# A fused attention and ternary feed-forward layer on one core: first keys through another PSUM bank, an early second input, and weight clipping moved from GpSimd to VectorE

### Which function is being tuned?

```
x = x + attention(layernorm(x))      # q, k, v from 32-wide latents; softmax over 512 keys per head
x = x + ffn(layernorm(x))            # relu(x W1q^T + b1) W2q^T + b2
Wq = clip(round(W / (mean|W| + 1e-5)), -1, 1)      # for W1 (1024x256) and W2 (256x1024)
```

### Which lines change?

- In step -2 `G0` writes to bank U (free then) and waits only for `T2` (new semaphore `t2_done`), not for GA; ScalarE's `output_weights(0)` moves behind it.
- Batch 1 is loaded at the start to `x2[0]`, and VectorE takes its statistics at the end of step -2; ScalarE normalises it from there to `xln`.
- From step -1 on, the next input is loaded to `xln` as soon as `gscr` has taken its rows, ahead of G0's keys.
- ScalarE no longer sends half of G1's keys in step -1; SyncE sends all twelve.
- `clip` moves from GpSimd to VectorE, slot 28 of step -1; sums and scales move from slots 14/15 to 20/21; the bias of the attention output moves from step -1 to step 0.
- New slots for the tasks of steps -1 and 0.

```
-FIRST_A = {-1: {0: "G1", 2: "V", 5: "X0", 7: "X1", 10: "K", 16: "G0", 26: "R"},
-           0: {1: "G1", 3: "V", 14: "X0", 16: "X1", 18: "K", 22: "G0", 29: "R"}}
-FIRST_V = {-1: {"G1": (0, 1), "ln stats a": (1, 0), "ln stats b": (1, 1), "K": (11, 1),
-               "G0": (17, 0)},
-           0: {"G1": (1, 1), "ln stats a": (4, 0), "ln stats b": (4, 1), "K": (19, 1),
-               "LT0": (21, 0), "rec0": (22, 0), "back0": (22, 1), "G0": (23, 0), "un0": (24, 0)}}
-FIRST_S = {-1: {"ln a": 4, "ln b": 4}, 0: {"ln a": 11, "ln b": 12}}
+FIRST_A = {-1: {0: "G1", 1: "V", 3: "X0", 5: "X1", 8: "K", 14: "G0", 26: "R"},
+           0: {1: "G1", 6: "V", 9: "X0", 11: "X1", 14: "K", 18: "G0", 29: "R"}}
+FIRST_V = {-1: {"G1": (0, 1), "K": (9, 1), "G0": (15, 0)},
+           0: {"G1": (1, 1), "ln stats a": (4, 0), "ln stats b": (4, 1), "K": (15, 1), "G0": (19, 0), "LT0": (21, 0), "rec0": (22, 0),
+               "back0": (22, 1), "un0": (24, 0)}}
+FIRST_S = {-1: {"ln a": 1, "ln b": 1}, 0: {"ln a": 7, "ln b": 8}}
...
-        SCALE_AT, TURN_AT = 14, 4
+        SCALE_AT, CLIP_AT, TURN_AT = 20, 28, 4
...
+            sp.dma_start(x2[0][:, :, :], x[1].rearrange("(t p) d -> p t d", p=P)).then_inc(x1_in, 16)
             at = loads(w_o)
...
-                        sp.dma_start(xln[:, :, :], x[1].rearrange("(t p) d -> p t d", p=P)).then_inc(x_in, 16)
...
-                    keys(p, 1, s > -1)
+                    keys(p, 1)
...
+                    if -2 < s < NB - 3:
+                        sp.wait_ge(g_sent, (s + 3) * 16)
+                        sp.dma_start(xln[:, :, :], x[s + 3].rearrange("(t p) d -> p t d", p=P)).then_inc(x_in, 16)
...
-                    if -2 < s < NB - 3:
-                        sp.dma_start(xln[:, :, :], x[s + 3].rearrange("(t p) d -> p t d", p=P)).then_inc(x_in, 16)
...
-                    if s == -1 and n == G_AT["pow"]:
-                        clip()
...
+            def clip():
+
+                dve.wait_ge(scale_done, 2)
+                v.tensor_scalar(w1n, w1n, grec[:, 0:1], -1.0, ALU.mult, ALU.max).then_inc(clip_done, 1)
+                for w in w2n:
+                    v.tensor_scalar(w, w, grec[:, 1:2], -1.0, ALU.mult, ALU.max).then_inc(clip_done, 1)
+                dve.wait_ge(clip_done, 1)
+                v.tensor_scalar(w1n, w1n, 1.0, MAGIC, ALU.min, ALU.add).then_inc(clip_done, 1)
+                dve.wait_ge(clip_done, 3)
+                for w in w2n:
+                    v.tensor_scalar(w, w, 1.0, MAGIC, ALU.min, ALU.add).then_inc(clip_done, 1)
...
                         if s == -2 and task == "G0":
                             output_weights(0)
+                            dve.wait_ge(x1_in, 16)
+                            ln_stats(x2[0], 0, 1, range(NT), True)
...
-                wait(pe, ga_free, n)
+                if st.s != -2 or task != "G0":
+                    wait(pe, ga_free, n)
...
-                    mm(GA[:, :], A1[:, c:c + P], T2[:, :], start=True, stop=False)
-                    last = mm(GA[:, :], A2[:, c:c + P], T2[:, :], start=False, stop=True)
+                        pe.wait_ge(t2_done, 1)
+                    c, bk = H + int(task[1]) * P, U if st.s == -2 else GA
+                    mm(bk[:, :], A1[:, c:c + P], T2[:, :], start=True, stop=False)
+                    last = mm(bk[:, :], A2[:, c:c + P], T2[:, :], start=False, stop=True)
```

More of the change, by code:

```diff
@@ L260, in layer_kernel @@
         x_in = sem("x_in")
+        x1_in = sem("x1_in")
         xln_done = sem("xln_done")
@@ L264, in layer_kernel @@
         kh_done = sem("kh_done")
+        t2_done = sem("t2_done")
         gh_done = sem("gh_done")
@@ L493, in step @@
                 if st.sm:
+                    if s == 0:
+                        sp.wait_ge(xln_done, 2)
                     if s == 1:
@@ L542, in norm @@
                                 ALU.mult).then_inc(nm_done[which], 1)
[L544 to L551, removed]
             def step(st):
@@ L677, in step @@
                                     latent_weights()
-                                if task == "K":
+                                if task == "G0":
                                     output_weights(0)
-                                if task == "G0":
                                     first_keys(st, task, 0)
@@ L683, in step @@
                             if s == -1:
-                                if task == "G1":
-                                    first_keys(st, task, 0)
                                 if task == "X1":
@@ L700, in normalize @@
                 act.wait_ge(nm_done[0], s + 3)
+                src = x2[0] if s == -1 else xln
+                if s == -1:
+                    act.wait_ge(g_sent, 16)
                 for t in (2 * i, 2 * i + 1):
-                    last = a.activation(xln[:, t, :], xln[:, t, :], ACT.Identity, bias=nmr[:, 0, t:t + 1],
+                    last = a.activation(xln[:, t, :], src[:, t, :], ACT.Identity, bias=nmr[:, 0, t:t + 1],
                                         scale=rstd[:, 0, t:t + 1])
@@ L751, in act_a_task @@
                                 act.wait_ge(k_first[j], (3 + (j == 0)) * 16)
-                    a.activation(gst[gr][:, 0, :], GA[:, :], ACT.Identity, bias=bG[:, gr:gr + 1]).then_inc(gh_done, 1)
+                    a.activation(gst[gr][:, 0, :], (U if s == -2 else GA)[:, :], ACT.Identity, bias=bG[:, gr:gr + 1]).then_inc(gh_done, 1)
             def act_f_task(st, task, n):
@@ L859, in step @@
                         inner_scales()
-                    if s == -1 and n == 28:
+                    if s == -1 and n == CLIP_AT:
+                        clip()
+                    if s == 0 and n == 4:
                         output_weights(1)
@@ L877, in dve_task @@
                         if task == "ln stats a":
-                            dve.wait_ge(x_in, (s + 3) * 16)
+                            dve.wait_ge(x_in, max(s + 2, 1) * 16)
                             ln_stats(xln, 0, s + 2, (0, 1), False)
@@ L922, in dve_a_task @@
                     v.scalar_tensor_tensor(T2[0:W, :], GA[W:2 * W, :], bkc[W:2 * W, 0:1], T2[W:2 * W, :].bitcast(F32),
-                                           ALU.add, ALU.subtract)
+                                           ALU.add, ALU.subtract).then_inc(t2_done, 1)
                     dve.wait_ge(kh_done, (s + 2) * 3 + 2)
@@ L933, in dve_a_task @@
                     dve.wait_ge(gh_done, (s + 1) * 2 + 2 if gr else (s + 2) * 2 + 1)
-                    v.scalar_tensor_tensor(gst[gr][:, 1, :], GA[:, :], bG[:, gr:gr + 1], gst[gr][:, 0, :].bitcast(F32),
+                    v.scalar_tensor_tensor(gst[gr][:, 1, :], (U if s == -2 else GA)[:, :], bG[:, gr:gr + 1], gst[gr][:, 0, :].bitcast(F32),
                                            ALU.add, ALU.subtract).then_inc(ga_free, 1)
@@ L1044, in inner_weights @@
                 if n % 2 == 0 and 0 <= i < 8:
-                    pe.wait_ge(clip_done, 2 if i < 4 else 6)
+                    pe.wait_ge(clip_done, 4 if i < 4 else 6)
                     wait(pe, turn_done, i)
@@ L1130, in step @@
                         inner_sums()
-                    if s == -1 and n == 28:
+                    if s == 0 and n == 3:
                         pe.wait_ge(scale_done, 1)
@@ L1155, in pe_a_task @@
                         pe.wait_ge(bg_done, 1)
-                    c = H + int(task[1]) * P
-                    mm(GA[:, :], A1[:, c:c + P], T2[:, :], start=True, stop=False)
-                    last = mm(GA[:, :], A2[:, c:c + P], T2[:, :], start=False, stop=True)
+                        pe.wait_ge(t2_done, 1)
+                    c, bk = H + int(task[1]) * P, U if st.s == -2 else GA
+                    mm(bk[:, :], A1[:, c:c + P], T2[:, :], start=True, stop=False)
+                    last = mm(bk[:, :], A2[:, c:c + P], T2[:, :], start=False, stop=True)
                 elif task == "V":
```

### What does the profiler show before the change?

One profiled execution on the slowest core, in us unless ns is written; L12 is line 12 of the kernel. 1 busy time (PEld: TensorE's weight loads), 2 busy tenths in 40 slices (PEclk: granted clock), 3 DMA queues, 4 the chain that ended last, 5 costly groups with the idle time before them and its releaser, 6 DMA issues.

```text
span 911.5 us, 13889 instructions
## 1 busy us (share of the span) xinstructions
PE 844.5 (93%) x4774; PEld 580.7 (64%) x4774; DVE 707.1 (78%) x1350; ACT 511.6 (56%) x921; POOL 678.8 (74%) x603
## 2 busy tenths in 40 slices
PE   6677888999999999999999999999999999999987
PEld 4344444577766667676766666676767666666666
DVE  4576865988889797979888897979788888975454
ACT  4244655665656565565666565655746565546521
POOL 2059785878878787978788787879787787789951
PEclk9767898999999999999999999999999999999999
DMA  6421041303131321313131312313131313110100
GB/s 197 104 60 45 12 117 26 83 23 106 44 107 45 94 58 43 103 25 103 32 105 45 108 44 65 87 32 102 30 102 40 106 45 83 45 47 1 47 24 24
DMA packets 51062, 59.39 MB, mean 65 GB/s; under 512 B 9552, under 2 KB 36496, under 8 KB 50928
## 3 DMA queue, kind: packets, MB, share of 16 engines
q1 hardware_dynamic: 49168, 57.23, 23.3%
q10 hardware_dynamic: 1824, 1.28, 0.7%
HBM read 21.25 MB, written 8.91 MB: 33 GB/s over the span
## 4 chain that ended last, share of the span: by engine, by line
PE 67%; DVE 17%; ACT 7%; POOL 4%; issue 2%; DMA 1%; SPq 0%; POOLq 0%; ACTq 0%
PE bST L1096 10%; PE bMX L1117 9%; PE bU L1080 8%; DVE shift L850 6%; PE bL L1071 3%; PE bGF L1201 3%; PE bGF L1202 3%; PE bGF L1181 3%; PE bGA L1151 3%; DVE hl L897 3%; PE bL L1201 3%; PE bU L1181 3%; PE bL L1202 3%; ACT E L660 2%; PE bGA L1146 2%; PE bL L1193 2%
## 5 line engine op out<-in xcount | busy, mean ns | idle before, releaser
L660 ACT ACTIVATE E<-bST 128x512 f32<-128x512 f32 x512 | 289.6, 596 | 265.4 <-PE bST L1096 263.8
L850 DVE TENSOR_REDUCE shift<-bMX 128x1 fp32r<-128x512 f32 x496 | 328.0, 678 | 84.2 <-PE bMX L1117 81.5
L576 POOL TENSOR_TENSOR esum<-esum,E 128x512 f32<-128x512 f32 x256 | 321.4, 1289 | 15.9 <-ACT E L660 15.8
L1096 PE MATMUL bST<-CQS,KS 106*128 106x512 f32 x512 | 220.0, 435 | 2.6 <-ACT E L660 2.4
L1117 PE MATMUL bMX<-KS,CQX 98*128 98x512 f32 x496 | 213.8, 437 | 7.4 <-DVE shift L850 3.2
L576 POOL TENSOR_TENSOR esum<-E 128x512 f32<-128x512 f32 x128 | 161.3, 1288 | 53.8 <-ACT E L660 53.8
L1096 PEld LDWEIGHTS bST<-CQS,KS 106*128 106x128 f32 x512 | 98.1, 192 | 73.0 <-issue 39.1
L1117 PEld LDWEIGHTS bMX<-KS,CQX 98*128 98x128 f32 x496 | 97.0, 196 | 36.8 <-DVE shift L850 14.4
L1080 PE MATMUL bU<-E,V 128*32 128x512 f32 x1024 | 118.4, 603 | 0.0
L580 POOL TENSOR_TENSOR hl<-w1nat,hh 128x512 fp32r<-128x512 f32 x32 | 41.1, 1285 | 48.8 <-ACT hh L766 48.8
L1080 PEld LDWEIGHTS bU<-E,V 128*32 128x32 f32 x1024 | 30.3, 111 | 70.7 <-issue 59.3
(11 more groups left out here) (220 smaller groups left out, 1508.0 us busy)
## 6 DMA issues: line engine op xcount, KB each, us to landing
KS<-gst SPq DMA_DIRECT2D x366, 64.0 KB, 4.9
xg<-in_L_attn_h_t SPq DMA_DIRECT2D x16, 512.0 KB, 4.5
x<-in_L_attn_h_t SPq DMA_DIRECT2D x16, 512.0 KB, 4.9
out<-w1nat SPq DMA_DIRECT2D x64, 128.0 KB, 3.8
CQS<-CQX SPq DMA_DIRECT2D x16, 192.0 KB, 2.5
KS<-gst ACTq DMA_DIRECT2D x18, 64.0 KB, 3.6
E<-in_L_attn_W_O SPq DMA_DIRECT2D x1, 1024.0 KB
w1nat<-in_L_ffn_W SPq DMA_DIRECT2D x1, 1024.0 KB, 8.2
```

The costliest lines, as they stand in the source:

```text
L576: g.tensor_tensor(esum[:, j, :], first, E[:, (q + kt) % NE, j, :], ALU.add).then_inc(es_done, 1)
L660: a.activation(E[:, q % NE, j, :], ST[n % 2][:, :], ACT.Exp, scale=SCALE).then_inc(e_done, 1)
L850: v.reduce_max(shift[b % 2][:, m % NT, KM + m // NT:KM + m // NT + 1], mx_bank(b, m)[0][:, :], AX.X).then_inc(mx_done, 1)
L1096: mm(ST[n % 2][:, :], KS[st.par][:, gr * G + j, kt * P:(kt + 1) * P], CQS[st.par][:, :], start=True, stop=True).then_inc(st_full, 1)
```

### What were the times without the change?

| | us |
|---|---|
| median of 3 runs (lowest, highest) | 912.58 (911.65, 913.41) |
| the profiled execution, its own time | 913.32 |
| its span, first to last instruction | 911.5 |
| busy: PE, DVE, POOL, ACT | 844.5, 707.1, 678.8, 511.6 |
| mean granted clock of TensorE | 0.968 of full speed |

### What did the forecast say?

The prediction took the opening before step 1, near 118 us, as what counts. Gains of 6.5 (step -1 with G0), 4.9 (stall) and 5.0 (copy) make 16.4: 913.3 to 896.9, median 0.7 lower, so 896.2 us; range 891 to 903.

### What happened to the run time?

Faster: a run takes 1.5% less time than it did.

The changed kernel took 898.38 us (median of 4 runs, 897.41 to 902.07) beside 913.0 for the kernel before (4 runs, 911.65 to 915.14): a ratio of 0.9845, 95% interval 0.9811 to 0.9879, which is 14.2 us less. Later runs of the same two kernels (5 and 17) gave 0.9852 (0.9835 to 0.9868). The forecast was 896.2 us, 16.4 us less.

A forecast was written before the change was run, and what follows sets the result against it.

The forecast's parts named there:

- G0 through U: Opening: G0 in bank U no longer waits for GA, so keys and first maximum come 2.0 us earlier.
- Step -1: First to last maximum of batch 0 shrinks from 31.3 to 26.8 us; gain 6.5 us including G0's 2.0, bounds 4.0 to 9.9.
- of the 4.4 us of waits I let 3.4 stay: VectorE's waits for TensorE in step -1: 3.4 of 4.4 us expected to remain, 1.0 to go.
- The clip: On VectorE between batch 0's last maximum and step 0: takes 4.7 us, costs nothing if under about 5.1.
- the rival of the slow clip: Clip on VectorE runs at the PSUM rate, 11.9 us, costing 6.8 of step 0: 903 us; 8%, alone or with the copy.
- The wide copy: VectorE's copy in step 0, blocked by GpSimd's additions, takes 1.2 us instead of 6.2: gain 5.0, bounds 0 and 5.7.
- The stall behind GpSimd: Step 0: TensorE's 4.9 us wait for ScalarE's turned weights, held up by GpSimd's factors after the clip, goes.
- VectorE's 6.1: VectorE's 6.1 us wait for the next maximum, the same stall seen from another engine; upper bound of that gain.
- TensorE's half clock: Rival: clock or waits hold step -1's gain, 898.7 us; no separate chance. Wrong if step 0's end moves up under 15 us.
- Later steps: Steps 0 to 12: sending the next input ahead of G0's keys was priced at nothing.
- the rival of the delayed keys: The 512 KB input ahead of G0's keys delays them, up to 3.0 us per step, 935 us in the end; 4%.
- The rival of a copy that stays blocked: VectorE reaches the copy before GpSimd's twelfth addition ends, waiting up to 5.7 us: 901 or more; 19% with more waits.

The follow-up runs named there:

- a_g0ga: Changed kernel with the first G0 through bank GA again, as in the kernel before; 898.85 us, ratio 0.9856.
- b_copyact: Kernel before with only the wide copy moved from VectorE to ScalarE (slot 20 of step 0); 913.96 us, ratio 1.001.
- a_same: Changed kernel once more, unaltered, for a second profile and a better median; 900.08 us, ratio 0.9852.
- a_xlate: Changed kernel with the input load of steps 0 to 12 back behind G0's keys, as in the kernel before; 898.03 us, ratio 0.9835.
- b_clip: Kernel before with only the clip moved from GpSimd to VectorE, slot 28 of step -1; 906.12 us, ratio 0.9922.
- a_k17: Changed kernel with step 0's K moved from slot 14 to 17 and G0 from 18 to 20; 898.99 us, ratio 0.9842.

### Why was the prediction right, and where it was not?

The time lies inside the range, 2 us above the forecast. The steps, in the prediction's order:

- *G0 through U*: 2.0 us at the first maximum, measured 2.3 in the trace of a_g0ga; 1.4 of it was left at the end there, and the times of the two kernels don't tell them apart.
- *Step -1*: 6.5 us with G0, measured 7.7 and 8.1 in the two profiles. The statistics and the load left as computed. What was mis-sized is "of the 4.4 us of waits I let 3.4 stay": from the first maximum to the end of the last it is 25.7 us, 1.1 less than forecast, and one wait of 1.74 us is the longest left.
- *The clip*: 4.7 us for 4.9, and hidden up to 5.1 for 5.2. This, the rival of the slow clip included, was the best supported step.
- *The wide copy*: its length fell as forecast, but narrowly. VectorE reached it at 86.36 instead of 81.5, as its waits for TensorE were left out of those 18 us, and GpSimd's last addition ended at 86.19 instead of 82 (85.08 and 84.91 in the second profile). That both slipped by as much was luck. And **the gain of 5.0 us was wrong**. The prediction asked what blocked the copy, and when the block would end, but not what TensorE did meanwhile. The product of 3.64 us and K's matmuls ran under it, and VectorE's next maxima stand behind them. b_copyact shows the term alone at nothing in time and some 0.3 us in the trace.
- *The stall behind GpSimd*: 4.9 us, taken from TensorE's wait, was too little. The clip's move alone brings 6.7 in the trace, 4.7 of the wait and 2.0 of matmuls that had run at the lower clock behind it, and 7.1 in time. VectorE's 6.1, the upper bound, came near that without being its cause. Together the two terms are 6.6 us in a_same and 4.1 in the first profile, instead of 9.9.
- *TensorE's half clock*: named as a rival and as a sign of being wrong, if it kept the end of step 0 from moving up by 15 us. R moved up by 11.9 us in the first profile and 14.8 in the second, so by this sign the prediction was wrong in step 0. The product that the maxima wait for took 1.2 and 1.7 us longer than before at a lower granted clock.
- *Later steps*: nothing, as a_xlate shows; the rival of the delayed keys falls with it.

By the profiles of the kernel before (911.5 us of span) and of a_same (895.6): 8.1 in step -1 and 6.6 in step 0 make the 14.8 us at R of step 0 (118.52 - 103.75), and 1.1 more come in step 1, which wasn't followed. So two errors of opposite sign, +1.6 and -3.3, partly cancelled; with the first profile they are +1.2 and -5.8, and step 1 loses 0.7. That the time came within 2 us of the forecast is in part luck. The rival of a copy that stays blocked named a near time (901) for a wrong reason: the copy was not blocked.

On the block the prediction drew on the Trainium skill (SBUF — State Buffer, Who interferes with whom): of VectorE in its two-port mode and GpSimd, the second to come blocks until the first is through. The traces agree: in the kernel before, in b_clip and in a_k17 the copy ended 0.55 to 0.56 us behind GpSimd's last addition, wherever it began, and the clip on VectorE, beside an idle GpSimd, was not held up. The length of the copy was rightly foreseen from this; what the length was worth had to be read from TensorE.

### What carries over to other kernels?

Before a long wait on one engine is booked as a gain, list what the other engines do during it: the wait is worth only what is left after the longest of these (here 6.24 us of block over 5.8 us of matmuls, worth nothing). A stall can cost more than its wait: behind TensorE's 4.9 us the same matmuls took 2 us longer at a lower granted clock, so look at the clock behind a stall as well as at its length. And parts of a change may need each other: the early opening and the new slots gained some 7 us with the clip on VectorE, and lost 2 with it on GpSimd.

### What did the runs show of the hardware?

The same clip took 29.2 us on GpSimd (7.17 us for 2048 elements per partition) and 4.9 on VectorE (1.28), 5.6 times less on the first instruction. The copy on VectorE that met GpSimd's eight additions in the kernel before began in the fourth of them (96.38, at 1.24 us each from 92.16) and waited for the four behind it as well, not only for the one under way. The same product of 32 matmuls took 3.64 us at a granted 1.00, 4.88 at 0.74 and 5.34 at 0.68, and the same twelve matmuls 2.75 at 1.00 and 4.44 at 0.62. Two executions of one kernel differed by 4.7 us, with a lower granted clock in the slower one, and in a_k17 the 1.7 us that a shorter wait won were lost to the clock before R.
